# One sort moved in two programs: where a graph-attention kernel ranks its third group of rows and takes the group's lists

## The chip, the cores and the metric

The kernel runs on one core of one Trainium2 chip. The metric is the device time of one execution in microseconds (us). Before the change the median of three runs is 667.64 us (665.69 to 668.14). The profiled execution took 669.35 us, of which the profile's span covers 667.6.

## The reference, cut to what matters

One layer of graph attention over 4096 rows of 256 values, with 8 heads. The adjacency matrix is 4096 x 4096 integers and has few ones: each row attends to its neighbours only.

```
q, k, v = h @ Wq.T + bq, h @ Wk.T + bk, h @ Wv.T + bv
scores  = where(mask == 0, -1e9, q . k / sqrt(32))     # mask = adj + identity
ctx     = softmax(scores) . v
h1      = layer_norm(h + ctx @ Wo.T + bo)
h2      = layer_norm(h1 + relu(h1 @ W1.T + b1) @ W2.T + b2)
```

## The kernel before

**Lists instead of a dense matrix.** The rows stand in 32 tiles of 128. For each tile ScalarE casts the adjacency rows, TensorE packs their bits into words, and VectorE reads the columns of the ones out of the words (`list_rows`). So each row gets a list of its neighbours. A gather per list place then fetches the neighbours' keys and values into a ring in SBUF (`fetch`, lines 534 to 546), issued by GpSimd.

**Sorting.** A tile needs as many gathers as its longest list has places. So the rows of a group of tiles are sorted by the length of their lists before they are gathered. There are three groups (10, 10 and 12 tiles). The third group goes through these pieces, each on one engine:

- `class_rows` (VectorE, line 841) notes each row's length class, and `count_classes` (TensorE) and `spread_totals` (VectorE, line 857) count the classes;
- `place_rows` (TensorE, line 1169) sums up where each row goes, into a bank of PSUM;
- `rank_rows` (VectorE, line 863) makes each row's rank from it, and `turns` (line 878) builds two large operands from the ranks, at lines 885 and 888;
- `turn_lists` (TensorE, line 1178) multiplies them, 12 matmuls of 216 columns in fp32, which is 24 records in the trace. It waits for both operands (`turned_to`);
- `take_lists` (VectorE, line 892) copies the sorted lists out of PSUM, and signals `rec_made`; `hold` (line 898) makes a mask from them. Gathers of the group wait for `rec_made`.

**Steps.** After the projections every engine runs a loop over steps n, written out by hand. The engines have no scheduler: each works off its own list in order, and semaphores hold it where it needs another's result. On VectorE a step (line 1022) is: `variance` or `mean_shift` of the layer norms, `first_sum(n - 3)`, `score_rows(n)` (lines 957 to 964), pieces of the sort, `gain_out`, `sum_values(n - 1)` (lines 974 to 985), whose last instruction writes `ctx`. On TensorE a step (line 1280) is: `turn_ctx(n - 2)` (line 1214), half of the first feed-forward matrix `ff1` (1244) in odd steps, `ff2` (1258) of the unit's first tile in even steps, `project_ctx(n - 2)` (1221 and 1223), the other half of `ff1`, `turn_h1` (1234) in even steps, `sort_ended`, and `ff2` of the second tile. On GpSimd a step is: `inverse_root` (line 554), `scatter` of finished rows (line 560), and the gathers that a table (`fetches`) gives the step.

**The third group's steps.** `sort_step` puts its classes in step 14. `place_rows` stands at the end of TensorE's step 15, `rank_rows` and `turns` in VectorE's step 16 behind `score_rows(16)`, `turn_lists` at the end of TensorE's step 16, and `take_lists` and `hold` in VectorE's step 17 behind `first_sum(14)`. `LISTED` tells the table of gathers from which step on a group's lists can be used.

**Who waits for whom here.** The first gather of tile 20, the third group's first, waits for `rec_made` and for `ctx` of tile 16, whose place in the ring it takes (line 538). `first_sum(n)` on VectorE waits for `project_ctx(n)` on TensorE. ScalarE's `keep_y`, `square_y`, `copy_h1b` of a unit stand ahead of the next step's `weigh` (line 618), for which `sum_values` waits.

Of the kernel before, what the change touches and what calls it, by code (L numbers as in the profile page):

```python
# [5 lines left out]
def graph_attention_kernel(nc, x, xT, adj, wqT, wkT, wvT, woT, w1T, w2T,  # L6
# [49 lines left out]
    group_of = [g for g in range(NG) for s in ORDER[g]]  # L56
    cap = [SLOTS[g][s] for g in range(NG) for s in ORDER[g]]

    LISTED = (0, 7, 17)
    RU = 42  # L60
    GB = 6
    ring_at, ring_after, gathers, gather_step = [], [], [], []
    for n in range(T):
# [8 lines left out]
        free = ring_after[n] + 1  # L72
        step = max(n - 4, min(n - 2, free + (free >= 4 and free % 2 == 0)), LISTED[group_of[n]])
        gather_step.append(max(step, gather_step[-1]) if n else 0)
# [31 lines left out]
    QUICK = 8  # L106
# [10 lines left out]
    sort_step = {list_step[FIRST[g] + SIZE[g] - 2]: g for g in range(1, NG)}  # L117
# [26 lines left out]
    with ctx:  # L144
# [617 lines left out]
        def _(dve):  # L762
# [11 lines left out]
            def link(ins):  # L774
                after(mark(ins))
# [87 lines left out]
            def rank_rows(g):  # L863

                z = SIZE[g]
                dve.wait_ge(places_ps, g + 1)
                dve.wait_ge(classed, g + 1)
                link(nc.vector.tensor_tensor(placed[:, 0:NCOL[g]], in_class[:, 0:NCOL[g]], sort_bank(g)[1], ALU.mult))
                link(nc.vector.tensor_reduce(rank[:, 0:z], placed[:, 0:NCOL[g]].rearrange("p (c t) -> p t c", c=CLASSES),
                                             AX.X, ALU.add))  # L870
                link(nc.vector.tensor_copy(rank_i[:, 0:z], rank[:, 0:z]))
                mark(nc.vector.tensor_scalar(rank_p[:, 0, 0:z], rank_i[:, 0:z], P - 1, None, ALU.bitwise_and))
                link(nc.vector.tensor_scalar(rank_p[:, 1, 0:z], rank_i[:, 0:z], 7, None, ALU.arith_shift_right))
                link(nc.vector.tensor_copy(place_of[:, :, 0:z], rank_p[:, :, 0:z]))
                link(nc.vector.tensor_tensor(in_tile[:, 0:z, 0:z], slot_no[:, 0:z].unsqueeze(1).to_broadcast([P, z, z]),
                                             place_of[:, 1, 0:z].unsqueeze(2).to_broadcast([P, z, z]), ALU.is_equal))

            def turns(g):

                z = SIZE[g]  # L880
                if g == 0:
                    dve.wait_ge(ring_cleared, 1)
                if g == 2:
                    dve.wait_ge(adj_cast, 2 * T)
                nc.vector.tensor_tensor(to_place[g], place_no[:, :].unsqueeze(1).to_broadcast([P, z, P]),
                                        place_of[:, 0, 0:z].unsqueeze(2).to_broadcast([P, z, P]), ALU.is_equal)\
                    .then_inc(turned_to, 1)
                nc.vector.tensor_tensor(to_tile[g], rec_list[:, 0:z, :].unsqueeze(2).to_broadcast([P, z, z, REC]),
                                        in_tile[:, 0:z, 0:z].unsqueeze(3).to_broadcast([P, z, z, REC]), ALU.mult)\
                    .then_inc(turned_to, 1)  # L890

            def take_lists(g):
                z = SIZE[g]
                dve.wait_ge(turned, g + 1)
                nc.vector.tensor_copy(rec[:, FIRST[g]:FIRST[g] + z, :].rearrange("p s w -> p (s w)"), sort_bank(g)[2])\
                    .then_inc(rec_made, 1)

            def hold(g):

                z = SIZE[g]  # L900
                t0, t1 = FIRST[g], FIRST[g] + z
                dve.wait_ge(rec_made, g + 1)
                link(nc.vector.tensor_tensor(held_to[:, t0:t1, :], slot_no[:, 0:S].unsqueeze(1).to_broadcast([P, z, S]),
                                             rec[:, t0:t1, S + 1:S + 2].to_broadcast([P, z, S]), ALU.is_lt))
                nc.vector.tensor_scalar(held_to[:, t0:t1, :], held_to[:, t0:t1, :], 2 * BIG, -BIG, ALU.mult,
                                        ALU.add).then_inc(held_ready, 1)
# [115 lines left out]
            for n in range(STEPS):  # L1022
                if n == FLAG_STEP + 2:
                    raise_flag()
                if (w := half_of(n, 5, NW)) is not None:
                    variance(w)
                if (w := half_of(n, 6, NW)) is not None:
                    mean_shift(w)
                if exists(n - 3):
                    first_sum(n - 3)  # L1030
                if (g := sort_step.get(n - 3)) is not None and n - 2 >= QUICK:
                    take_lists(g)
                    hold(g)
                for t in cleared_in(n):
                    clear_diagonal(t)
                if exists(n):
                    score_rows(n)
                for t in listed_in(n):
                    end = list_rows(t)
                if n in sort_step:  # L1040
                    after(end)
                    class_rows(sort_step[n])
                if (g := sort_step.get(n - 1)) is not None:
                    spread_totals(g)
                    if n < QUICK:
                        rank_rows(g)
                        turns(g)
                if (g := sort_step.get(n - 2)) is not None and n - 1 >= QUICK:
                    rank_rows(g)
                    turns(g)  # L1050
                if n == FLAG_STEP:
                    flag_bad_rows()
                for u, k in outs_at(n):
                    gain_out(u, k)
                if exists(n - 1):
                    sum_values(n - 1)
                if (g := sort_step.get(n - 1)) is not None and n < QUICK:
                    take_lists(g)
                    hold(g)

            def dense():
                seen = [0]
# [63 lines left out]
        def _(pe):  # L1126
# [51 lines left out]
            def turn_lists(g):  # L1178

                z = SIZE[g]  # L1180
                pe.wait_ge(turned_to, 2 * (g + 1))
                for t in range(z):
                    ins = nc.tensor.matmul(sort_bank(g)[2], to_place[g][:, t, :], to_tile[g][:, t, :, :].rearrange("p s w -> p (s w)"),  # L1183
                                           start=t == 0, stop=t == z - 1)
                ins.then_inc(turned, 1)
# [79 lines left out]
            def sort_begun(n):  # L1265

                if (g := sort_step.get(n - 1)) is not None:
                    count_classes(g)
                    if n < QUICK:
                        place_rows(g)  # L1270
                        turn_lists(g)

            def sort_ended(n):
                if n >= QUICK:
                    if (g := sort_step.get(n - 1)) is not None:
                        place_rows(g)
                    if (g := sort_step.get(n - 2)) is not None and n - 1 >= QUICK:
                        turn_lists(g)

            for n in range(STEPS):  # L1280
                if exists(n - 2):
# [114 lines left out]
```

## Time and profile before

| | before |
|---|---|
| median of the runs shown | 667.64 us |
| profiled execution | 669.35 us |
| its span | 667.6 us |
| TensorE, VectorE busy | 77%, 72% of the span |
| GpSimd, ScalarE busy | 54%, 48% |
| chain that ended last | VectorE 46%, TensorE 23%, DMA 10%, issue 9%, GpSimd 7% |
| mean granted clock of TensorE | 0.887 |

PE is TensorE, PEld its weight loads, DVE VectorE, ACT ScalarE, POOL GpSimd. The busy shares are means over stages. In the first 140 us the adjacency rows come in and the projections are made. From there to about 575 us the steps run, and from 575 us on TensorE works off the last feed-forward units. The sort of the third group stands between 371 and 414 us.

### The profile page before, as it was taken

To read this page: it belongs to the slowest core of one execution; us is meant where nothing else is said; L and a number is where in the kernel's file an instruction comes from. 1 tells how busy PE (TensorE), PEld (TensorE's weight loads), DVE (VectorE), ACT (ScalarE), POOL (GpSimd) and SP (SyncE) were. 2 spreads that over 40 slices of the span, in tenths; PEclk is the share of its full clock that TensorE was granted. 3 is DMA by queue.
4 is the path that set the end of the run, shared out by engine and by line. 5 is a ranking of instruction groups with operands and counts; after the bars stand their busy time and mean duration, and the time that the engine had idled before them with its cause. 6 is when DMAs were issued, how large, how long until landed. Compare 5 with 4: busy or idle time off the path is not lost.

```text
span 667.6 us, 8453 instructions
## 1 busy us (share of the span) xinstructions
PE 513.3 (77%) x2354; PEld 390.6 (59%) x2354; DVE 480.8 (72%) x1150; ACT 319.8 (48%) x673; POOL 362.8 (54%) x389
## 2 busy tenths in 40 slices
PE   2899999806554379885969688999999776899990
PEld 1556655504332267663757567777787565787880
DVE  7565547639798978999849998999765979851112
ACT  1433443415664345764683431565655542646541
POOL 6412212157724558563774188788888888531123
PEclk9999999867856688897997888999999987999995
DMA  7999999999999656876882045445552354300001
GB/s 245 374 402 415 411 411 414 399 402 340 413 410 386 247 169 237 303 279 216 332 238 73 7 129 161 139 132 156 179 163 83 89 157 123 103 17 17 17 18 48
DMA packets 49136, 147.78 MB, mean 221 GB/s; under 512 B 13054, under 2 KB 24076, under 8 KB 40896
## 3 DMA queue, kind: packets, MB, share of 16 engines
q0 software_dynamic: 23792, 71.94, 32.1%
q1 hardware_dynamic: 25296, 75.26, 29.8%
q8 instruction: 22, 0.36, 0.2%
q14 instruction: 26, 0.21, 0.1%
HBM read 141.32 MB, written 20.97 MB: 243 GB/s over the span
## 4 chain that ended last, share of the span: by engine, by line
DVE 46%; PE 23%; DMA 10%; issue 9%; POOL 7%; ACT 3%; SPq 1%; POOLq 1%; DVEq 0%; ACTq 0%
DMA adj_i_sb<-in_adj 7%; DVE score L958 7%; DVE ring L957 7%; DVE ring L977 6%; PE bank L1258 5%; PE bank L1244 5%; DVE ring L981 4%; POOL ring L544 4%; PE bank L1135 3%; PE bank L1153 3%; PE bank L1183 2%; DVE words_left L802 2%; DMA ring<-rec_scratch,rec 1%; DVE words L806 1%; PE bank L1137 1%
## 5 line engine op out<-in xcount | busy, mean ns | idle before, releaser
L544 POOL DMA_INDIRECT ring<-rec_scratch,rec x172 | 207.2, 1205 | 52.2 <-issue 51.9
L604 ACT ACTIVATE adj_b_sb<-adj_i_sb 128x2048 bf16<-128x2048 int32 x64 | 121.9, 1906 | 94.2 <-DMA adj_i_sb<-in_adj 90.3
L1244 PE MATMUL bank<-h1T,w_sb 128*128 128x256 f32 x512 | 126.8, 401 | 13.8 <-ACT uT L678 13.8
L1258 PE MATMUL bank<-w_sb,uT 128*128 128x256 f32 x512 | 120.1, 389 | 3.5 <-ACT uT L678 3.4
L1244 PEld LDWEIGHTS bank<-h1T,w_sb 128*128 128x128 f32 x512 | 101.5, 203 | 32.0 <-issue 17.4
L1258 PEld LDWEIGHTS bank<-w_sb,uT 128*128 128x128 f32 x512 | 97.3, 195 | 18.8 <-ACT uT L678 6.1
L1153 PE MATMUL bank<-adj_b_sb,bit_diag 128*128 128x256 bf16 x512 | 78.7, 317 | 26.9 <-DVE adj_b_sb L793 21.6
L678 ACT ACTIVATE uT<-bank,cols 128x256 f32<-128x256 f32 x128 | 58.3, 474 | 73.4 <-PE bank L1244 73.3
L540 POOL DMA_INDIRECT ring<-rec_scratch,rec x32 | 50.2, 1568 | 66.3 <-issue 50.4
L1153 PEld LDWEIGHTS bank<-adj_b_sb,bit_diag 128*128 128x128 bf16 x512 | 56.9, 113 | 45.1 <-issue 23.9
L1135 PE MATMUL bank<-early,ring 128*128 128x512 f32 x128 | 63.8, 623 | 15.7 <-DMA early<-in_bv 11.7
L560 POOL DMA_INDIRECT out_h<-y_sb,rec x32 | 45.7, 1428 | 48.1 <-DVE shift L1011 29.9
L957 DVE TENSOR_TENSOR ring<-ring 128x1280 f32<-128x1280 f32 (+6 forms) x32 | 59.2, 1851 | 8.6 <-DMA ring<-rec_scratch,rec 8.6
L1214 PE MATMUL bank<-ident,ctx 128*128 128x128 f32 x64 | 15.2, 324 | 64.7 <-DVE ctx L985 64.7
L977 DVE TENSOR_TENSOR ring<-ring,weight 128x1280 f32<-128x1280 f32 (+6 forms) x32 | 59.5, 1861 | 1.1
L958 DVE TENSOR_REDUCE score<-ring 128x40 f32<-128x1280 f32 (+6 forms) x32 | 59.3, 1853 | 1.1
L1214 PEld LDWEIGHTS bank<-ident,ctx 128*128 128x128 f32 x64 | 8.1, 157 | 70.3 <-DVE ctx L985 69.7
L981 DVE TENSOR_TENSOR ring<-ring 128x512 f32<-128x512 f32 (+4 forms) x60 | 46.8, 781 | 2.1
L640 ACT ACTIVATE y_sb<-bank 128x256 f32<-128x256 f32 x32 | 12.2, 381 | 67.6 <-PE bank L1261 67.6
L1135 PEld LDWEIGHTS bank<-early,ring 128*128 128x128 f32 x128 | 24.1, 197 | 34.6 <-issue 19.6
L554 POOL TENSOR_TENSOR rstd<-var,neg_half 128x4 f32<-128x4 f32 (+1 forms) x19 | 20.0, 1052 | 39.1 <-DVE var L1003 38.8
L1223 PE MATMUL bank<-wo_sb,attT 128*128 128x256 f32 x128 | 39.0, 430 | 0.0
(145 smaller groups left out, 706.6 us busy)
## 6 DMA issues: line engine op xcount, KB each, us to landing
adj_i_sb<-in_adj SPq DMA_DIRECT2D x64, 1024.0 KB, 9.4
rec_scratch<-y_sb POOLq DMA_DIRECT2D x12, 384.0 KB, 7.0
ring<-in_xT SPq DMA_DIRECT2D x32, 128.0 KB, 11.7
rec_scratch<-uT POOLq DMA_DIRECT2D x10, 384.0 KB, 8.1
rec_scratch<-ring POOLq DMA_DIRECT2D x10, 384.0 KB, 7.3
ring<-rec_scratch,rec POOLq DMA_INDIRECT x204, 5.0
rec_scratch<-in_x POOLq DMA_DIRECT2D x8, 384.0 KB, 9.3
w_sb<-in_w1T SPq DMA_DIRECT2D x1, 1024.0 KB, 12.1
```

Source lines behind the costliest of these rows:

```text
L540: pool.indirect_dma_start(ring[:, u:u + 2, :].rearrange("p u n -> p (u n)"), None, rec_dram, bass.IndirectOffsetOnAxis(rec[:, s, S:S + 1], 0),
L544: pool.indirect_dma_start(ring[:, u + 2 + i, :], None, kv_rows, bass.IndirectOffsetOnAxis(rec[:, s, i:i + 1], 0), bounds_check=2 * N - 1, ...
L604: nc.scalar.activation(adj_b_sb[:, i % BB, :], adj_i_sb[:, i % AB, :], ACT.Square, accum_out=row_sum[:, t, half:half + 1]).then_inc(adj_ca ...
L678: nc.scalar.activation(uT[:, f, :], ff1_ps_at(u, f), ACT.Relu, bias=b1_sb[:, f:f + 1])\
L957: link(nc.vector.tensor_tensor(keys, keys, ring[:, u, D:2 * D].unsqueeze(1).to_broadcast([P, c + 1, D]), ALU.mult))
L958: link(nc.vector.tensor_reduce(score[:, 0:c + 1, :], keys.rearrange("p c (h d) -> p c h d", h=H), AX.X, ALU.add))
L977: link(nc.vector.tensor_tensor(by_head, by_head, w.unsqueeze(3).to_broadcast([P, c + 1, H, DK]), ALU.mult))
L981: link(nc.vector.tensor_tensor(values[:, 0:half, :], values[:, 0:half, :], values[:, left - half:left, :], ALU.add))
L1135: nc.tensor.matmul(bank[j % 2][:, :], rows[:, k, :], wkv_sb[:, k, :], start=k == 0, stop=k == KD - 1)
L1153: ins = nc.tensor.matmul(words_ps(t), bit_diag[:, a, :], adj_b_sb[:, i % BB, c * B:(c + 1) * B], start=half == 0 and c == 0, stop=False)
L1244: ins = nc.tensor.matmul(ff1_ps_at(u, f), w1_sb[:, k, f * P:(f + 1) * P], h1T[:, k, :], start=k == 0, stop=k == KD - 1)
L1258: nc.tensor.matmul(ff2_bank(u, i)[:, 0:D], uT[:, f, i * P:(i + 1) * P], w2_sb[:, f, :], start=f == 0, stop=False)
```

## The change

The order of the third group's sort changes in two programs. In VectorE's, `rank_rows` and `turns` stand at the end of step 15 instead of in the middle of step 16, and `take_lists` and `hold` in the middle of step 16 instead of at the start of step 17. In TensorE's, `turn_lists` stands in `sort_begun(16)`, which is behind `turn_ctx(14)` and ahead of `ff2` of step 16, instead of in `sort_ended(16)`. The groups 0 and 1 keep their places. `LISTED` of the third group goes from 17 to 16; the table of gathers that comes out of it is the same, entry for entry. ScalarE's, GpSimd's and SyncE's programs are the same instructions in the same order.

```diff
-    LISTED = (0, 7, 17)
+    LISTED = (0, 7, 16)
...
@@ VectorE's step n
                 if exists(n - 3):
                     first_sum(n - 3)
-                if (g := sort_step.get(n - 3)) is not None and n - 2 >= QUICK:
-                    take_lists(g)
-                    hold(g)
...
                 if (g := sort_step.get(n - 2)) is not None and n - 1 >= QUICK:
-                    rank_rows(g)
-                    turns(g)
+                    take_lists(g)
+                    hold(g)
...
                 if exists(n - 1):
                     sum_values(n - 1)
-                if (g := sort_step.get(n - 1)) is not None and n < QUICK:
-                    take_lists(g)
-                    hold(g)
+                if (g := sort_step.get(n - 1)) is not None:
+                    if n < QUICK:
+                        take_lists(g)
+                        hold(g)
+                    else:
+                        rank_rows(g)
+                        turns(g)
...
@@ TensorE's sort_begun and sort_ended
                     if n < QUICK:
                         place_rows(g)
                         turn_lists(g)
+                if (g := sort_step.get(n - 2)) is not None and n - 1 >= QUICK:
+                    turn_lists(g)
...
                     if (g := sort_step.get(n - 1)) is not None:
                         place_rows(g)
-                    if (g := sort_step.get(n - 2)) is not None and n - 1 >= QUICK:
-                        turn_lists(g)
```

On VectorE, at the end of step 15 (L985 writes `ctx` of tile 14, L1011 and L993 open step 16, L957 to L964 are `score_rows(16)`, and L868 and L869 begin `rank_rows`):

```order
 L985 TENSOR_TENSOR ctx<-ring 128x256
-L1011 SCALAR_TENSOR_TENSOR shift<-sums,rstd 128x4
-L993 SCALAR_TENSOR_TENSOR early,sums<-bank,early 128x256
-L957 TENSOR_TENSOR ring<-ring 128x6x256
-L958 TENSOR_REDUCE score<-ring 128x48
-L960 TENSOR_TENSOR score<-score,held_to 128x40
-L962 TENSOR_REDUCE top<-score 128x8
-L964 TENSOR_TENSOR below<-score,top 128x48
 L868 TENSOR_TENSOR placed<-in_class,bank 128x192
 L869 TENSOR_REDUCE rank<-placed 128x12
```

The ranks no longer stand behind `mean_shift`, `first_sum(13)` and `score_rows(16)`, but ahead of them.

Also on VectorE, behind `score_rows(16)` (L895 is `take_lists`, L903 and L905 are `hold`, L1018 and L1020 `gain_out`, L974 begins `sum_values(15)`):

```order
+L962 TENSOR_REDUCE top<-score 128x8
+L964 TENSOR_TENSOR below<-score,top 128x48
 L895 CAST rec<-bank 128x216
 L903 TENSOR_TENSOR held_to<-slot_no,rec 128x192
 L905 TENSOR_SCALAR held_to<-held_to 128x192
+L1018 TENSOR_TENSOR y_sb<-y_sb,g_sb 128x256
+L1020 TENSOR_TENSOR y_sb<-y_sb,be_sb 128x256
+L974 TENSOR_REDUCE den<-weight 128x8
```

The lists are taken straight behind `score_rows(16)`, with `gain_out` and `sum_values(15)` behind them; before, those two stood between the turn's operands and the taking.

On TensorE, step 16 before (`turn_ctx`, `ff2` of the first tile, `project_ctx`, `turn_h1`, `turn_lists`, `ff2` of the second tile):

```order
L1214 MATMUL bank<-ident,ctx 128x128 x2
L1258 MATMUL bank<-w_sb,uT 128x256 x8
L1261 MATMUL bank<-ident,h1bT 128x128 x2
L1221 MATMUL bank<-bo_sb,ones_row 128x256
L1223 MATMUL bank<-wo_sb,attT 128x256 x2
L1234 MATMUL bank<-ident,early 128x128 x4
L1183 MATMUL bank<-adj_i_sb 128x216 x12
L1258 MATMUL bank<-w_sb,uT 128x256 x8
```

and now, where the line numbers from 1078 on are one higher:

```order
L1215 MATMUL bank<-ident,ctx 128x128 x2
L1184 MATMUL bank<-adj_i_sb 128x216 x12
L1259 MATMUL bank<-w_sb,uT 128x256 x8
L1262 MATMUL bank<-ident,h1bT 128x128 x2
L1222 MATMUL bank<-bo_sb,ones_row 128x256
L1224 MATMUL bank<-wo_sb,attT 128x256 x2
L1235 MATMUL bank<-ident,early 128x128 x4
L1259 MATMUL bank<-w_sb,uT 128x256 x8
```

`ff2`, `project_ctx(14)` and `turn_h1(5)` stood ahead of the lists' turn and now stand behind it.

## Rows read from the trace of the kernel before

**Rows 1.** GpSimd in order of time (start us, us, engine line op)

```profile
402.87 1.92 POOL L544 DMA_INDIRECT ring<-rec_scratch,rec  x1 [0.30 <-issue]
...
414.21 3.13 POOL L554 TENSOR_TENSOR rstd<-var,neg_half 128x4 f32<-128x4 f32 x1
...
423.99 1.14 POOL L544 DMA_INDIRECT ring<-rec_scratch,rec  x1 [0.30 <-issue]
425.57 1.85 POOL L540 DMA_INDIRECT ring<-rec_scratch,rec  x1 [0.43 <-issue]
427.72 1.00 POOL L544 DMA_INDIRECT ring<-rec_scratch,rec  x1 [0.30 <-issue]
```

**Rows 2.** VectorE in order of time, behind the sort

```profile
468.62 0.15 DVE L923 TENSOR_SCALAR bad_int<-bank 1x1 int32<-1x1 f32 x1 [1.17 <-PE bank L1308]
470.28 0.16 DVE L1011 SCALAR_TENSOR_TENSOR shift<-sums,rstd 128x4 f32<-128x4 f32 x1 [1.52 <-POOL rstd L554]
```

**Rows 3.** VectorE in order of time, steps 15 to 17

```profile
395.59 0.15 DVE L1011 SCALAR_TENSOR_TENSOR shift<-sums,rstd 128x4 f32<-128x4 f32 x1
...
400.21 0.35 DVE L868 TENSOR_TENSOR placed<-in_class,bank 128x192 f32<-128x192 bf16 x1
...
403.84 2.85 DVE L888 TENSOR_TENSOR adj_i_sb<-rec_list,in_tile 128x2592 f32<-128x2592 f32 x1
406.61 0.42 DVE L1018 TENSOR_TENSOR y_sb<-y_sb,g_sb 128x256 f32<-128x256 f32 x1
...
410.55 0.42 DVE L993 SCALAR_TENSOR_TENSOR early<-bank,early 128x256 f32<-128x256 f32 x1
...
413.11 0.38 DVE L895 CAST rec<-bank 128x216 uint32<-128x216 f32 x1 [2.14 <-PE bank L1183]
...
414.16 2.27 DVE L957 TENSOR_TENSOR ring<-ring 128x2048 f32<-128x2048 f32 x1
...
424.30 0.43 DVE L985 TENSOR_TENSOR ctx<-ring 128x256 f32<-128x256 f32 x1
```

**Rows 4.** TensorE in order of time, steps 15 to 18

```profile
392.51 0.43 PE L1174 MATMUL bank<-earlier,total 128*128 128x192 bf16 x2
395.72 0.44 PE L1214 MATMUL bank<-ident,ctx 128*128 128x128 f32 x2 [2.78 <-DVE ctx L985]
...
406.74 6.33 PE L1183 MATMUL bank<-adj_i_sb 128*128 128x216 f32 x24 [2.87 <-DVE adj_i_sb L888]
...
416.81 0.38 PE L1214 MATMUL bank<-ident,ctx 128*128 128x128 f32 x2
...
422.38 1.13 PE L1223 MATMUL bank<-wo_sb,attT 128*128 128x256 f32 x4
...
427.53 3.72 PE L1258 MATMUL bank<-w_sb,uT 128*128 128x256 f32 x16 [0.35 <-ACT uT L678]
...
433.22 0.60 PE L1234 MATMUL bank<-ident,early 128*128 128x128 f32 x4
...
437.56 0.38 PE L1214 MATMUL bank<-ident,ctx 128*128 128x128 f32 x2
```

**Rows 5.** Windows behind TensorE's idle times (the number behind POOL's is the granted clock)

```profile
350.90:361.20 10.30, 10.25 (x28) 7.42 (x29) 9.72 (x33) 2.52 (x6) 4.94 (x4) 0.59 0.36 106
380.10:387.40 7.30, 7.25 (x21) 5.52 (x21) 7.02 (x16) 2.59 (x7) 5.48 (x5) 0.55 0.48 147
395.70:401.20 5.50, 5.48 (x19) 4.52 (x20) 5.29 (x11) 2.16 (x6) 4.58 (x4) 0.69 0.50 146
406.70:412.90 6.20, 6.16 (x24) 5.94 (x25) 4.07 (x11) 0.00 (x0) 4.95 (x5) 0.72 0.44 109
```

**Rows 6.** TensorE's two longer idle times, in order of time

```profile
350.95 2.05 PE L1244 MATMUL bank<-h1T,w_sb 128*128 128x256 f32 x4 [5.61 <-ACT uT L678]
...
380.15 0.69 PE L1214 MATMUL bank<-ident,ctx 128*128 128x128 f32 x2 [5.04 <-DVE ctx L985]
```

**Rows 7.** Busy time in the 43 us behind tile 20's first gather (columns as rows 5)

```profile
427.00:470.00 43.00, 40.34 (x193) 32.63 (x192) 38.85 (x74) 24.95 (x72) 35.73 (x27) 1.00 0.54 158
```

## The prediction

> **What bounds the kernel now.** I read first the chain that ended last and the busy shares (the table above): VectorE carries 46% of the chain, TensorE 23%, and neither is busy all the time, so the place decides. Then each engine in order of time around the sort, and last the windows with the granted clock. The reader is to see three things.
>
> First, from 381 us on GpSimd issues gathers, scatters and inverse roots without a pause. Down to 574 us every gap there is about 0.30 us or less, what two issues have between them anyway, but for one [rows 1]. Second, behind the sort VectorE waits for GpSimd, not the other way round: `mean_shift` of step 22 stood 1.52 us for the inverse root, with 1.17 us for the flag's sum just ahead [rows 2]. So a microsecond saved on VectorE alone is lost again at 470 us; what counts is when GpSimd gets on. Third, there is one place between 381 and 470 us where GpSimd itself waits. Tile 20's first gather, the third group's first, starts at 425.57 with a gap of 0.43 instead of 0.30 us [rows 1]. It needs `ctx` of tile 16, which VectorE ends at 424.30 + 0.43 = 424.73 [rows 3]; the same step from `ctx` to gather is about 0.84 us. So here both programs meet within 0.13 us. GpSimd gains at most 0.13 us if VectorE comes sooner, and loses nearly all of it if VectorE comes later. The lists themselves are ready long before: `take_lists` starts at 413.11 [rows 3], 12 us ahead.
>
> The question is therefore only: when does VectorE end `ctx` of tile 16?
>
> **The change, part by part.** No instruction is added or removed, and GpSimd's table of gathers is the same, so LISTED costs and brings nothing. On VectorE, from 395.59 to that `ctx`, there are 424.73 - 395.59 = 29.14 us, 2.14 of them the wait for the lists' turn [rows 3]: 27.00 us of work. The change can remove the 2.14 us, and must not put another wait in its place.
>
> *VectorE's part.* The ranks and operands take 406.61 - 400.21 = 6.40 us, `mean_shift`, `first_sum(13)` and `score_rows(16)` take 400.21 - 395.59 = 4.62 us [rows 3]. The ranks start at 395.59 now. They need the places, which TensorE ended at 392.51 + 0.43 = 392.94 [rows 4]: no new wait. The second operand is done at 403.84 + 2.85 = 406.69 before [rows 3], so 402.07 now. VectorE reaches `take_lists` at 395.59 + 6.40 + 4.62 = 406.61.
>
> *TensorE's part.* Before, its idle time from 392.94 was filled at 395.72 with 0.44 us of `turn_ctx` and then with `ff2` and `project_ctx(14)`, and the turn followed at 406.74 [rows 4]. Now behind `turn_ctx` (ended 396.16) stands the turn, and TensorE is idle until the operands come, 402.12: two idle times of 2.78 and 2.87 us become one of 2.78 and one of 5.96 us. Then come the turn, `ff2` of the first tile and `project_ctx(14)`. At full clock the turn is 6.20 us x 0.72 = 4.46 us [rows 5], and the same `ff2` and `project_ctx` two steps later took 433.22 - 427.53 = 5.69 us, with the granted clock at full [rows 4].
>
> *The clock.* Behind an idle time TensorE runs for a while at its lower level, 1.2 instead of 2.4 GHz. What that costs is the window's length times what is missing of the clock: 5.50 x 0.31 = 1.7 us behind the idle time of 2.78, 6.20 x 0.28 = 1.7 behind 2.87, but 7.30 x 0.45 = 3.3 us behind 5.04 and 10.30 x 0.41 = 4.2 us behind 5.61 [rows 4 to 6]. For 5.96 us I take the mean of the two longer ones, 3.75 us; the ends are 1.7 and 4.2.
>
> *The sum.* VectorE now waits twice: at `take_lists` for the turn, and at `first_sum(14)` for `project_ctx(14)`, which stood ahead of the turn and now stands behind it. The later one decides. Without waits VectorE would be at `first_sum(14)` at 406.61 + 1.05 (`take_lists` and `hold`, 414.16 - 413.11) + 3.94 (410.55 - 406.61) = 411.60 [rows 3]. TensorE delivers at 402.12 + 4.46 + 5.69 + 3.75 = 416.02. The waits are 4.42 us together where 2.14 stood: `ctx` of tile 16 comes 2.28 us later, the gather of tile 20 by 2.28 - 0.13 = 2.15 us. At the ends of the clock's cost it is +0.1 and +2.6 us.
>
> Does GpSimd have the time anyway? Its own readiness was 423.99 + 1.14 + 0.30 = 425.43 [rows 1], and `ctx` plus 0.84 is 427.85 now. Its inverse root of step 17 follows VectorE's `variance(6)`, which comes at about 414.8 to 415.7 instead of 410.5; GpSimd was there at 414.21, but stood 3.13 us in that instruction, where an unhindered instruction takes about 1.0 [rows 1]; the excess is there because VectorE's L957 began at 414.16 and ran to 416.43 [rows 3]. Delayed by one it mostly loses the other. I count GpSimd ready at about 425.7 and its wait for `ctx` as the one that decides.
>
> The Trainium skill ("SBUF — State Buffer", section "Who interferes with whom") says that a VectorE instruction with two inputs in SBUF contends with a GpSimd instruction that reads SBUF, and infers that the making of descriptors is spared. The inverse root's 3.13 us agrees with the first. The gather at 402.87, 1.92 us long, speaks against the second. By the page's inference GpSimd would be ready sooner still, and the sum would be the same.
>
> Behind 427 us VectorE and GpSimd are as far apart as before, both some 2.2 us later, so the rest repeats. The sum is made within one execution of 669.35 us; it goes as a difference onto the median: 667.64 + 2.15 = 669.8 us.
>
> **The rivals.**
>
> *A, the forecast:* the new waits are 3.0 to 5.0 us; +1.0 to +2.7 us, 669.8 us.
>
> *B, the turn costs what the short idle times cost:* the clock's loss is 1.7 us; the waits are 2.4 us where 2.14 stood: +0.1 us, 667.8 us. For it: there is one cold start less than before (the operands and `ff2` share it). Against it: both rows behind idle times of over 5 us show 3.3 and more. The Trainium skill ("TensorE: Matmul & The Clock Gate", section "What's actually happening") says that the throttled state is the default and that activity releases it; by that alone a start costs the same however long the idle time was, which is this rival. The trace here agrees on the two levels, and does not on the equal price.
>
> *C, TensorE stays behind:* it is slower by more than the sum. TensorE reaches `turn_ctx(15)` at 416.02 + 4.34 (437.56 - 433.22) = 420.36 instead of 416.81 [rows 4], 3.55 us later, and has hardly a pause until 470 us, while VectorE is 2.28 later. The 1.27 us between them must be covered by slack. `project_ctx(15)` ended at 422.38 + 1.13 = 423.51 and was wanted at 424.73 [rows 3, 4]: 1.22 us, just not enough. The flag's sum let VectorE go at 468.62, and the inverse root only at 470.28 [rows 2]: 1.66 us, just enough. If ScalarE's own work between adds some tenths, TensorE's delay reaches GpSimd whole: +3.55 us, 671.2 us, and 671.6 with the clock's dearer end. It decides from the point where TensorE falls more than 1.66 us behind VectorE.
>
> *D, GpSimd's stalls are drawn anew:* in the 43 us behind tile 20's first gather, GpSimd is busy for 35.73 us with 27 instructions [rows 7], where 27 unhindered ones of 1.0 us [rows 1] would be 27.0; 8.7 us are stalls behind VectorE's long instructions. If the two programs come to stand otherwise to each other, up to two thirds of it go, or a third more comes: 667.64 + 2.15 - 5.8 = 664.0 us, or 667.64 + 2.15 + 2.9 = 672.7 us. For it: each stall hangs on tenths. Against it: both are shifted by the same wait.
>
> **How the numbers follow.** A change within 0.5%, that is 664.3 to 671.0 us, can't be told from none. A has 0.47, B 0.21, C 0.20, D 0.12. A alone lies within 0.5% but for a tail of 0.05 above 671.0; B within; C mostly above (0.16); D goes each way with 0.05, rest within. Slower by over 0.5%: 0.05 + 0.16 + 0.04 = 0.25. Faster: 0.07, from D. Same: 0.68. The range takes in B with the runs' own spread below it, and C above: 666.0 to 672.2 us; A's own is 668.6 to 671.
>
> **What would show it.** VectorE's ranks begin at about 395.6 without a wait. TensorE is idle from 396.2 to 402.1 and then grants a clock of about 0.5 for its turn, which takes 7.5 us or more instead of 6.33. `take_lists` waits 3 us or so for the turn, `first_sum(14)` about 0.7 to 1 us for TensorE's L1224. Tile 20's first gather starts at about 427.7 instead of 425.57, and its gap is over 1 us. The prediction is wrong if that gather starts before 426 us, if the turn runs at full clock, or if GpSimd's gap there is 0.30 us while the end has moved.

## The result, and the profile after

The changed kernel takes 669.71 us (median of 8 runs, 668.45 to 671.94), the kernel before 667.26 us in the same comparison: a ratio of 1.0037, 95% interval 1.0020 to 1.0054, so 2.5 us slower (1.3 to 3.6). A second comparison gave 1.0018 (1.0004 to 1.0032), 1.2 us. The forecast was +2.15 us.

The spans of two executions differ by the loading stage too, so they are no good measure of 2 us: the profiled span is 668.0 us after and 667.6 before, and in two executions of the changed kernel the same gather of tile 17 starts at 379.85 and at 377.30 us. What can be compared is the time from a common event. I take GpSimd's first gather of tile 17, which stands ahead of everything that the change moves, waits for `ctx` of tile 13, and begins the stretch without pauses. It is this row of the kernel before (start us, us, engine line op, idle time before it):

```profile
381.04 1.47 POOL L540 DMA_INDIRECT ring<-rec_scratch,rec  x1 [17.01 <-issue]
```

and this one of the changed kernel, followed in the same view by what answers to [rows 1]:

```profile
379.85 1.47 POOL L540 DMA_INDIRECT ring<-rec_scratch,rec  x1 [17.02 <-issue]
...
396.63 2.40 POOL L544 DMA_INDIRECT ring<-rec_scratch,rec  x1 [0.30 <-issue]
...
414.07 1.04 POOL L554 TENSOR_TENSOR rstd<-var,neg_half 128x4 f32<-128x4 f32 x1
...
422.08 2.09 POOL L544 DMA_INDIRECT ring<-rec_scratch,rec  x1 [0.30 <-issue]
426.05 1.85 POOL L540 DMA_INDIRECT ring<-rec_scratch,rec  x1 [1.88 <-issue]
```

The last row is tile 20's first gather. Its gap was 0.43 us and is 1.88 us. Counted from tile 17's gather it starts at 46.20 us instead of 44.53: 1.67 us later. At GpSimd's last gather 1.59 us of it are there. That is all the loss that the traces show; it lies inside both measured intervals.

VectorE of the changed kernel in order of time, what answers to [rows 3]:

```profile
400.84 0.15 DVE L1011 SCALAR_TENSOR_TENSOR shift<-sums,rstd 128x4 f32<-128x4 f32 x1
...
408.10 0.38 DVE L895 CAST rec<-bank 128x216 uint32<-128x216 f32 x1 [2.55 <-PE bank L1184]
...
414.28 0.42 DVE L993 SCALAR_TENSOR_TENSOR early<-bank,early 128x256 f32<-128x256 f32 x1 [1.16 <-PE bank L1235]
...
424.78 0.42 DVE L985 TENSOR_TENSOR ctx<-ring 128x256 f32<-128x256 f32 x1
```

Where one wait of 2.14 us stood there are two, 2.55 and 1.16 us, 3.71 together. The releaser of the second is not what the prediction named: L1235 is `turn_h1`, not `project_ctx`.

TensorE of the changed kernel, what answers to [rows 4]:

```profile
394.53 0.44 PE L1215 MATMUL bank<-ident,ctx 128*128 128x128 f32 x2 [2.78 <-DVE ctx L985]
400.98 7.08 PE L1184 MATMUL bank<-adj_i_sb 128*128 128x216 f32 x24 [6.01 <-DVE adj_i_sb L888]
407.89 3.62 PE L1259 MATMUL bank<-w_sb,uT 128*128 128x256 f32 x16
...
412.51 1.13 PE L1224 MATMUL bank<-wo_sb,attT 128*128 128x256 f32 x4
413.48 0.60 PE L1235 MATMUL bank<-ident,early 128*128 128x128 f32 x4
...
417.81 0.38 PE L1215 MATMUL bank<-ident,ctx 128*128 128x128 f32 x2
```

The idle time is 6.01 us where 2.87 stood, the turn takes 7.08 us where it took 6.33, and `ff2`, `project_ctx(14)` and `turn_h1(5)` follow it. The windows of the turn and of what follows, and the 43 us behind tile 20's gather (columns as in [rows 5]; the number behind POOL's is the granted clock):

```profile
400.98:407.89 6.91, 6.91 (x24) 6.56 (x25) 4.43 (x8) 1.58 (x4) 5.67 (x5) 0.64 0.59 171
407.89:413.50 5.61, 5.61 (x28) 4.59 (x28) 4.76 (x12) 1.07 (x4) 4.42 (x4) 1.00 0.60 168
427.50:470.50 43.00, 40.34 (x193) 32.55 (x192) 38.80 (x74) 24.92 (x73) 35.74 (x27) 1.00 0.54 157
```

The clock is 0.64 in the turn and full behind it: 0.50, the lower of its two levels, from 400.98 to 405.00 us and 1.00 from 406.50 us on. In the last window GpSimd is busy for 35.74 us with 27 instructions, where [rows 7] has 35.73. This alone says little: GpSimd has no pauses there but the gaps, so that a window of 43 us is full whatever stalls are in it (`ranks_alone`, below, has other ones and 35.84 us). Better is the time from tile 20's first gather to the last: 147.47 us, and 147.55 before. The stalls behind the sort are the same ones.

### The profile page after: what moved, and what is told of

Same layout as the page of the kernel before. It is cut to its first block, busy times and chain, and to the rows that moved or that the text cites. A ratio compares the mean times of both kernels' runs of the same rounds, so it can differ in the third digit from the quotient of the medians.

```text
span 668.0 us, 8453 instructions
## 1 busy us (share of the span) xinstructions
PE 515.2 (77%) x2354; PEld 392.0 (59%) x2354; DVE 480.3 (72%) x1150; ACT 320.1 (48%) x673; POOL 362.7 (54%) x389
## 4 chain that ended last, share of the span: by engine, by line
DVE 44%; PE 25%; issue 10%; DMA 9%; POOL 7%; ACT 3%; POOLq 1%; DVEq 0%; SPq 0%; ACTq 0%
DVE score L958 6%; DVE ring L957 6%; PE bank L1259 6%; DVE ring L977 5%; DMA adj_i_sb<-in_adj 5%; PE bank L1245 5%; DVE ring L981 4%; POOL ring L544 4%; PE bank L1136 3%; PE bank L1154 3%; PE bank L1184 2%; DMA ring<-in_xT 2%; PE bank L1138 2%; DVE ring L777 2%; DVE words_left L802 1%
## 5 line engine op out<-in xcount | busy, mean ns | idle before, releaser
L957 DVE TENSOR_TENSOR ring<-ring 128x1280 f32<-128x1280 f32 (+6 forms) x32 | 59.2, 1852 | 9.5 <-DMA ring<-rec_scratch,rec 9.5
L977 DVE TENSOR_TENSOR ring<-ring,weight 128x1280 f32<-128x1280 f32 (+6 forms) x32 | 59.5, 1860 | 1.1
L958 DVE TENSOR_REDUCE score<-ring 128x40 f32<-128x1280 f32 (+6 forms) x32 | 59.3, 1853 | 1.1
L554 POOL TENSOR_TENSOR rstd<-var,neg_half 128x4 f32<-128x4 f32 (+1 forms) x19 | 17.9, 943 | 39.0 <-DVE var L1003 38.8
```

The costliest lines, as they stand in the source:

```text
L957: link(nc.vector.tensor_tensor(keys, keys, ring[:, u, D:2 * D].unsqueeze(1).to_broadcast([P, c + 1, D]), ALU.mult))
L958: link(nc.vector.tensor_reduce(score[:, 0:c + 1, :], keys.rearrange("p c (h d) -> p c h d", h=H), AX.X, ALU.add))
L977: link(nc.vector.tensor_tensor(by_head, by_head, w.unsqueeze(3).to_broadcast([P, c + 1, H, DK]), ALU.mult))
```

## The experiments

Nine other kernels were run, and the changed one again, each compared with the kernel before on its own chip. The table has what the traces gave. "Waits" are VectorE's at `take_lists` and at `first_sum(14)`, but for the last row, whose second is at `sum_values(16)`. The columns behind it count from tile 17's first gather: the end of `ctx` of tile 16 on VectorE, the start of tile 20's first gather, and the start of GpSimd's last gather.

| kernel | time against before (95%) | waits | ctx(16) | gather 20 | last gather |
|---|---|---|---|---|---|
| before | | 2.14 + 0 | 43.69 | 44.53 | 192.08 |
| changed | 1.0037 (1.0020 to 1.0054) | 2.55 + 1.16 | 45.35 | 46.20 | 193.67 |
| changed_again | 1.0018 (1.0004 to 1.0032) | 2.43 + 1.02 | 45.25 | 46.09 | 193.72 |
| ranks_alone | 0.9982 (0.9969 to 0.9995) | 0 + 0 | 41.33 | 45.64 | 191.70 |
| turn_alone | 1.0097 (1.0078 to 1.0117) | 0 + 8.80 | 50.30 | 51.15 | 198.72 |
| turn_behind | 0.9995 (0.9977 to 1.0013) | 2.54 + 0 | 44.08 | 44.91 | 192.52 |
| filled | 1.0009 (0.9992 to 1.0026) | 0 + 1.22 | 42.93 | 45.92 | 192.59 |
| project_first | 0.9999 (0.9987 to 1.0012) | 2.40 + 0 | 44.19 | 45.03 | 192.59 |
| skip_changed | 1.0028 (1.0011 to 1.0045) | 2.41 + 1.01 | 45.24 | 46.08 | 193.65 |
| skip_ranks | 0.9987 (0.9971 to 1.0002) | 0 + 0 | 41.35 | 44.36 | 191.13 |
| project_second | 1.0029 (1.0017 to 1.0041) | 2.44 + 1.03 | 45.26 | 46.10 | 194.04 |
| both_second | 1.0036 (1.0022 to 1.0051) | 2.61 + 1.45 | 45.58 | 46.42 | 194.53 |

From GpSimd's last gather to its last scatter it is 85.3 us in every one of these kernels (277.36 - 192.08 before, 278.95 - 193.67 after), so the last column moves the end one to one.

### The two parts apart

`ranks_alone` has VectorE's ranks early and leaves the turn and the taking of the lists:

```diff
@@ VectorE's step n, against before
-                if (g := sort_step.get(n - 2)) is not None and n - 1 >= QUICK:
-                    rank_rows(g)
-                    turns(g)
...
-                if (g := sort_step.get(n - 1)) is not None and n < QUICK:
-                    take_lists(g)
-                    hold(g)
+                if (g := sort_step.get(n - 1)) is not None:
+                    if n < QUICK:
+                        take_lists(g)
+                        hold(g)
+                    else:
+                        rank_rows(g)
+                        turns(g)
```

> One part alone: VectorE's ranks and operands at the end of step 15, the turn and the taking of the lists where they were. My theory (GpSimd sets the pace from 381 us on and waits only for ctx of tile 16): TensorE is no longer idle for 2.87 us ahead of the turn, VectorE's wait of 2.14 us for the turn goes to 0, ctx of tile 16 comes about 2.1 us sooner after ctx of tile 13, and still the time falls by no more than 0.1 to 0.5 us, since GpSimd is only 0.13 us away from its own readiness. Rival 1 (VectorE sets the pace): the time falls by about 2.1 us. Rival 2 (GpSimd's stalls are drawn anew, since VectorE stands 2 us otherwise to it up to step 22): anything from -3 to +3 us, and the busy time of GpSimd's 27 instructions behind tile 20's first gather moves by the same from 35.7 us.

`turn_alone` has only the changed kernel's `turn_lists` in `sort_begun(16)`:

```diff
@@ TensorE's sort_begun, against before
+                if (g := sort_step.get(n - 2)) is not None and n - 1 >= QUICK:
+                    turn_lists(g)
...
@@ TensorE's sort_ended
-                    if (g := sort_step.get(n - 2)) is not None and n - 1 >= QUICK:
-                        turn_lists(g)
```

> The other part alone: the turn stands ahead of ff2 and project_ctx(14) on TensorE, VectorE's program as before the change. My theory (project_ctx(14) behind the turn holds first_sum(14), and so ctx of tile 16 and GpSimd): TensorE is idle from 396 to about 406.7, the turn takes 7 us or more, first_sum(14) waits until about 419.3 instead of starting at 410.55; ctx of tile 16 comes 6.5 us later and the time rises by 6.4 us (5 to 8). Rival (only the taking of the lists counts, which comes at about the old time): within 1 us of before.

`turn_behind` is the other way round, the changed kernel with that edit taken back:

> The changed kernel with TensorE's program as before the change: VectorE ranks and takes early, but the turn stands behind ff2, project_ctx(14) and turn_h1. My theory: TensorE has no idle time ahead of the turn and starts it about 23.5 us after GpSimd's gather of tile 17, as in the kernel with the ranks alone; it ends at about 28.0; VectorE, which wants the lists at 25.7, waits about 2.4 us there and nowhere else, so ctx of tile 16 comes 0.2 to 0.4 us later than before the change: the time is within 0.5 us of before. Rival (VectorE's early taking is what costs, not the order on TensorE): as the changed kernel, 1.5 us and more over before.

The turn alone, VectorE of that kernel in order of time:

```profile
407.33 0.16 DVE L1003 TENSOR_SCALAR var<-squares 128x4 f32<-128x4 f32 x1
416.30 0.42 DVE L993 SCALAR_TENSOR_TENSOR early<-bank,early 128x256 f32<-128x256 f32 x1 [8.80 <-PE bank L1234]
416.65 0.38 DVE L895 CAST rec<-bank 128x216 uint32<-128x216 f32 x1
```

One wait of 8.80 us; `ctx` of tile 16 is 6.61 us later than before, tile 20's gather 6.62, the last gather 6.64, and the measured time 0.97% or 6.5 us. What VectorE loses there arrives at the end undiminished. The time lies inside the 5 to 8 us expected.

The ranks alone, VectorE and then TensorE:

```profile
408.34 0.16 DVE L1003 TENSOR_SCALAR var<-squares 128x4 f32<-128x4 f32 x1
408.41 0.42 DVE L993 SCALAR_TENSOR_TENSOR early<-bank,early 128x256 f32<-128x256 f32 x1
408.75 0.08 DVE L993 DVE_READ_ACCUMULATOR early<-bank,early 128x1 f32 x1
408.75 0.38 DVE L895 CAST rec<-bank 128x216 uint32<-128x216 f32 x1
```

```profile
402.06 0.66 PE L1235 MATMUL bank<-ident,early 128*128 128x128 f32 x4 [0.71 <-ACT early L656]
402.55 4.55 PE L1184 MATMUL bank<-adj_i_sb 128*128 128x216 f32 x24
```

No wait is left on VectorE, and the turn takes 4.55 us since TensorE comes to it from work (the granted clock from its start at 402.55 to 406.94 is 1.00). `ctx` of tile 16 is 2.36 us sooner than before, but tile 20's gather is 1.11 us later, with a gap of 0.30:

```profile
424.67 1.00 POOL L540 DMA_INDIRECT ring<-rec_scratch,rec  x1 [0.30 <-issue]
```

GpSimd was not ready, because its own stalls in the stretch fell otherwise. The time fell by 0.18% or 1.2 us (0.3 to 2.1). By the last gather 0.4 us of it are explained; the rest is inside the interval. So 2.36 us gained on VectorE bring a sixth (by the trace) to a half (by the time) of that, while 6.6 us lost cost 6.6. The theory's 0.1 to 0.5 us agree with the trace, but its reason does not: it took GpSimd's readiness as fixed, 0.13 us ahead of the gather, and this readiness moved. The theory's rival 2 comes nearer. Its sign, the busy time of 27 instructions, is blind to this (35.84 against 35.73 us, in a window that is always full); from tile 20's first gather to the last it is 146.06 instead of 147.55 us.

With `turn_behind` the early taking waits 2.54 us and nothing else, and the time is that of before. VectorE's half of the change costs nothing that can be measured (0.9977 to 1.0013); it is the turn's place on TensorE that costs.

### What GpSimd waits for

`skip_changed` and `skip_ranks` leave out one gather (the last list place of tile 19), in the changed kernel and in `ranks_alone`. It stands ahead of tile 20's first gather.

```diff
-        gathers.append((gathers[n - GB] if n >= GB else 0) + 16 * (cap[n] + 1))
+        gathers.append((gathers[n - GB] if n >= GB else 0) + 16 * (cap[n] + 1 - (n == 19)))
...
                 for tile, i in fetches.get(n, ()):
-                    fetch(tile, i)
+                    if (tile, i) != (19, 5):
+                        fetch(tile, i)
```

> The changed kernel without one gather: the last list place of tile 19 isn't fetched (its ring place keeps what lay there). It is one GpSimd instruction of about 1.3 us with its gap, ahead of tile 20's first gather. My theory (in the changed kernel GpSimd waits 1.58 us there for ctx of tile 16): nothing is gained, GpSimd's gap ahead of tile 20's first gather grows by about 1.3 us to 3.2 us, and the time is that of the changed kernel within 0.4 us. Rival (GpSimd's own work sets the pace there too): 1.3 us under the changed kernel.

> The kernel with the ranks alone moved, without the same one gather of tile 19. My theory (there ctx of tile 16 is ready 3.5 us before GpSimd gets to tile 20, so GpSimd's own work sets the pace): tile 20's first gather comes 1.3 us sooner, 44.3 us after tile 17's instead of 45.6, and the time falls by 0.5 to 2 us against the kernel with the ranks alone, since GpSimd's stalls behind it are drawn anew too. Rival (VectorE sets the pace): no difference.

GpSimd of `skip_changed` in order of time:

```profile
419.61 1.00 POOL L544 DMA_INDIRECT ring<-rec_scratch,rec  x1 [0.30 <-issue]
424.88 1.85 POOL L540 DMA_INDIRECT ring<-rec_scratch,rec  x1 [4.27 <-issue]
```

The gap grew from 1.88 to 4.27 us, by the 2.09 us that the missing gather had taken with its stall, plus 0.30; the 3.2 us expected had counted a gather without a stall. The gather of tile 20 stayed at 46.08 us and the last at 193.65, and the median is 670.01 us where the changed kernel has 669.73 beside it: in the changed kernel GpSimd's work in this stretch does not count, `ctx` of tile 16 does. In `skip_ranks` tile 20's gather came 1.28 us sooner with a gap of 0.30; there GpSimd's own work sets the pace. Of the 1.28 us, 0.57 were left at the last gather, and the time (0.9987 against 0.9982) shows no gain, which I had put at 0.5 to 2 us; with intervals of some 0.9 us to each side, 0.57 us can't be seen in it. What was lost of the 1.28 us lies in the stalls behind, which are other ones as soon as GpSimd stands otherwise to VectorE.

### The clock

`filled` has work of no use in the idle time:

```diff
+                    pe.wait_ge(h1bT_ready, (n - 6) // 2 * KD)
+                    for _ in range(26):
+                        nc.tensor.matmul(bank[2][:, 0:256], bit_diag[:, A, :], word_no[:, :], start=True, stop=True)
                     turn_lists(g)
```

> The changed kernel with 26 matmuls of no use (bf16, 256 columns, into a bank that is free then) ahead of the turn, so that TensorE is busy where it was idle for 6.0 us. My theory (a loss of clock behind the idle time is 2.4 us of the 3.7 us that VectorE now waits): the turn takes about 4.6 instead of 7.1 us, VectorE waits under 1.5 us in all, ctx of tile 16 comes at least as soon as before the change, and the time is within 0.5 us of before, 1.5 to 2.4 us under the changed kernel. Rival (the order on TensorE costs it, whatever the clock): as the changed kernel, +1.5 us or more over before.

TensorE of that kernel, and the turn's window:

```profile
394.60 4.67 PE L1276 MATMUL bank<-word_no,bit_diag 128*128 128x256 bf16 x26
400.77 4.65 PE L1184 MATMUL bank<-adj_i_sb 128*128 128x216 f32 x24 [1.51 <-DVE adj_i_sb L888]
```

```profile
400.77:405.40 4.63, 4.63 (x25) 4.63 (x26) 4.43 (x8) 1.59 (x4) 3.72 (x4) 1.00 0.55 156
```

The turn runs at full clock and takes 4.65 us instead of 7.08. VectorE's wait for the lists is gone, `ctx` of tile 16 is 2.42 us sooner than in the changed kernel and the last gather 1.08 us; the time is 0.09% over before, where the changed kernel had 0.37% and 0.18%. That the turn's clock costs is shown; how much of the time it is, only roughly, since GpSimd was ready 1.3 us later here than in the changed kernel (45.92 against 422.08 + 2.09 + 0.30 - 379.85 = 44.62) and ate the rest. The 1.5 to 2.4 us that I had expected against the changed kernel are not in the trace, which has 1.08.

### Which piece behind the turn holds first_sum(14)

`project_first` moves `project_ctx(14)` into the idle time:

```diff
                 if (g := sort_step.get(n - 2)) is not None and n - 1 >= QUICK:
+                    project_ctx(n - 2)
                     turn_lists(g)
...
-                if exists(n - 2):
+                if exists(n - 2) and (n - 2 not in sort_step or n < 10):
                     project_ctx(n - 2)
```

> The changed kernel with project_ctx(14) ahead of the turn instead of behind ff2, in TensorE's idle time. My theory: first_sum(14) waits no more (1.16 us in the changed kernel), only take_lists still waits for the turn, 2.0 to 2.6 us; ctx of tile 16 comes 1.2 us sooner than in the changed kernel and 0 to 0.5 us later than before the change; the time is 0 to 0.5 us over before. Rival (the wait at take_lists takes up the other): no gain on the changed kernel, +1.6 us and more over before.

The second wait is gone, as expected, and the time is that of before (0.9999); the last gather is still 0.51 us later than before. But this fits two readings: with 1.6 us of work taken from behind the turn, `turn_h1(5)` comes sooner too. `project_second` and `both_second` tell them apart: the same two edits with `project_ctx(14)` behind `turn_lists(g)`, and then with `turn_h1(5)` right behind that.

> The changed kernel with project_ctx(14) straight behind the turn and ahead of ff2; turn_h1(5) stays behind ff2. Theory 1 (first_sum(14) waits in the changed kernel for turn_h1(5), whose end frees the buffer that it writes, not for project_ctx(14)): nothing changes, first_sum(14) still starts 34.3 to 34.5 us after tile 17's gather, with a wait of 1.0 to 1.2 us, and the time is that of the changed kernel, 1 to 2.5 us over before. Theory 2, that of my prediction (project_ctx(14) holds it): the wait goes to 0, and the time falls by about 1.1 us against the changed kernel.

> As the last one, with turn_h1(5) too ahead of ff2. Theory 1: first_sum(14) waits no more, only take_lists does (2.4 us, against 2.14 us before the change); tile 20's first gather comes about 45.0 us after tile 17's, and the time is 0 to 0.5 us over before. Theory 3 (ff2 itself or the bank that it writes holds first_sum): as the changed kernel.

TensorE of `project_second` in order of time:

```profile
406.89 1.13 PE L1224 MATMUL bank<-wo_sb,attT 128*128 128x256 f32 x4
407.85 3.62 PE L1259 MATMUL bank<-w_sb,uT 128*128 128x256 f32 x16
411.31 0.61 PE L1262 MATMUL bank<-ident,h1bT 128*128 128x128 f32 x4
411.75 0.60 PE L1235 MATMUL bank<-ident,early 128*128 128x128 f32 x4
```

and its VectorE:

```profile
412.56 0.42 DVE L993 SCALAR_TENSOR_TENSOR early<-bank,early 128x256 f32<-128x256 f32 x1 [1.03 <-PE bank L1235]
```

`project_ctx(14)` is done at 408.02, and `first_sum(14)` still starts at 412.56, 0.21 us behind the end of `turn_h1(5)` at 412.35. In the changed kernel it is 414.28 - (413.48 + 0.60) = 0.20 us, in `turn_alone` it is L1234 that is named. So `turn_h1(5)` holds it: `first_sum(14)` writes the buffer of unit 5's rows again (`wait(dve, h1T_ps, u - 1)`, line 991), and these must have been turned.

This kernel's last gather is 0.37 us later than the changed kernel's (194.04 against 193.67), though tile 20's first gather is not (46.10 against 46.20). Its VectorE and GpSimd there:

```profile
444.03 0.43 DVE L993 SCALAR_TENSOR_TENSOR early<-bank,early 128x256 f32<-128x256 f32 x1 [0.30 <-PE bank L1224]
```

```profile
444.54 2.74 POOL L544 DMA_INDIRECT ring<-rec_scratch,rec  x1 [0.30 <-issue]
```

`first_sum(17)` waits 0.30 us for `project_ctx(17)`, and the gather that stalls behind VectorE's next instruction takes 2.74 us instead of 2.35. In `both_second` it is 0.37 and 2.81 us. There TensorE's delay reaches GpSimd.

In `both_second` the wait at `first_sum(14)` is gone, and the time is no better. VectorE of that kernel:

```profile
412.58 0.42 DVE L993 SCALAR_TENSOR_TENSOR early<-bank,early 128x256 f32<-128x256 f32 x1
...
420.69 0.24 DVE L974 TENSOR_REDUCE den<-weight 128x8 f32<-128x48 f32 x1 [1.45 <-ACT weight L618]
```

and its TensorE:

```profile
409.62 3.62 PE L1259 MATMUL bank<-w_sb,uT 128*128 128x256 f32 x16
413.08 0.61 PE L1262 MATMUL bank<-ident,h1bT 128*128 128x128 f32 x4
414.34 3.69 PE L1259 MATMUL bank<-w_sb,uT 128*128 128x256 f32 x16 [0.66 <-ACT y_sb L640]
```

The two `ff2` now follow each other directly, and the second waits 0.66 us until ScalarE has copied the first out of the bank. ScalarE's `weigh(16)` stands behind the copy of the second, and VectorE waits 1.45 us for it. My expectation of 0 to 0.5 us over before was wrong: I had counted the wait that goes, and not the one behind it. Tile 20's first gather came at 46.42 us instead of the 45.0 expected.

### The changed kernel again

> The changed kernel once more, for a second trace and a comparison on the same chip as the others: the wait at take_lists is 2.0 to 3.5 us, at first_sum(14) 1.0 to 1.3 us, tile 20's first gather comes 46 to 47 us after tile 17's, the granted clock of the turn is 0.6 to 0.75, and the time is 1.5 to 2.5 us over before.

The trace repeats the first within 0.15 us: waits of 2.43 and 1.02, the gather at 46.09. The time, 0.18% or 1.2 us over, is under the 1.5 to 2.5 us that I had written down. Both traces say +1.6 us at the last gather, which lies in both intervals.

## Why the prediction was right, and where it was not

**The number: right, and in part by luck.** 669.8 us was forecast and 669.71 measured, but the second comparison gave +1.2 us where the first gave +2.5, and the traces give +1.6. The agreement with +2.15 is closer than the runs' spread allows to claim, and two errors in the sum stood against each other, as told below.

**The place that decides: right.** Tile 20's first gather, held by `ctx` of tile 16, was named as the one point where GpSimd waits [rows 1]. The gap went from 0.43 to 1.88 us, and `ctx` to gather stayed at 0.85 us. `turn_alone` showed that a loss there arrives whole; `skip_changed` that GpSimd's work there doesn't count in the changed kernel; `ranks_alone` that a gain there is mostly lost. The step "a microsecond saved on VectorE alone is lost again" holds for the larger part, not for all.

**VectorE's work: right.** It reached `take_lists` at 408.10 - 2.55 = 405.55, which is 25.70 us after tile 17's gather, against 406.61 - 381.04 = 25.57 forecast.

**The clock's cost: mis-sized.** The prediction took 3.75 us, from two idle times of over 5 us [rows 5, 6], and let it grow with the idle time. Measured are 6.91 x 0.36 = 2.5 us behind 6.01 us; the turn took 7.08 us and not the 7.5 or more that was given as a sign. Against `filled` it is the same by another way: 7.08 - 4.65 = 2.4 us. `turn_alone` has the longest idle time, 10.57 us, and the smallest cost behind any idle time of over 5 us. TensorE's turn there, and its window:

```profile
403.60 6.48 PE L1183 MATMUL bank<-adj_i_sb 128*128 128x216 f32 x24 [10.57 <-DVE adj_i_sb L888]
```

```profile
403.60:410.00 6.40, 6.40 (x25) 6.17 (x26) 3.69 (x9) 0.00 (x0) 4.91 (x5) 0.71 0.42 107
```

6.40 x 0.29 = 1.9 us. In `project_first` the turn takes 6.93 us behind only 2.32 us of idle time, 2.3 us more than in `filled`. So the cost does not grow with the idle time; the bounds of 1.7 and 4.2 us held. What sets it between them no run here shows. The Trainium skill ("TensorE: Matmul & The Clock Gate", section "What's actually happening") says that the throttled state is the default and that activity releases it; the equal price of every start is what the prediction made of this as rival B. The traces agree in so far as the length of the idle time does not set the cost, and do not agree on an equal price, with 1.7 to 4.2 us. B's 1.7 us is 0.8 us off the measured 2.5, the mean taken 1.25.

**What the second wait is for: wrong.** The sum let `first_sum(14)` go at the end of `project_ctx(14)`. `project_second` shows that `turn_h1(5)` holds it, which ends 0.4 us later, and the semaphore's way is 0.2 us more. With the measured clock the sum would have been 0.67 + 2.5 = 3.2 us of waits; with `turn_h1` it is 3.8, and 3.71 is in the trace. So two errors stood against each other: 1.25 us too much for the clock, 0.6 us too little for the order. The forecast of 4.42 us of waits became 3.71, and +2.15 us at the gather became +1.67.

**GpSimd's readiness: right.** 425.7 was forecast, 44.66 us after tile 17's gather; it was 44.62. The sum came out, its parts did so only in part. The inverse root came later and lost its stall, as forecast (1.04 instead of 3.13 us), but not because of `variance(6)`, which was done 0.95 us before it: gathers ahead of it had been stalled, the one at 399.34 for 2.46 us where its counterpart took 1.01. Behind it the gather at 422.08 took 2.09 us where [rows 1] has 1.14.

**The rest repeats: right.** From tile 20's gather to the last it is 147.55 us before, 147.47 after, 147.57 with the turn alone. Where VectorE keeps its distance to GpSimd, the stalls are the same; where it doesn't, they are not (146.06 with the ranks alone). Rival D was real, but needs another distance. In `project_second` and `both_second` the stretch is longer, 147.94 and 148.11 us, by rival C.

**Rival C** did not come about in the changed kernel, but it was near. The flag's sum, which it had as its limit, let VectorE go at 469.63, and the inverse root at 470.73:

```profile
469.63 0.15 DVE L923 TENSOR_SCALAR bad_int<-bank 1x1 int32<-1x1 f32 x1 [1.72 <-PE bank L1309]
470.73 0.16 DVE L1011 SCALAR_TENSOR_TENSOR shift<-sums,rstd 128x4 f32<-128x4 f32 x1 [0.96 <-POOL rstd L554]
```

TensorE had fallen behind VectorE there, and of the slack of 1.66 us 1.1 us was left. The narrowest place was another one, which the prediction did not look at: `first_sum(17)` behind `project_ctx(17)`. TensorE and VectorE of the changed kernel:

```profile
444.13 1.13 PE L1224 MATMUL bank<-wo_sb,attT 128*128 128x256 f32 x4
```

```profile
445.37 0.41 DVE L993 SCALAR_TENSOR_TENSOR early<-bank,early 128x256 f32<-128x256 f32 x1
```

VectorE starts 0.11 us behind TensorE's end. In `project_second`, where it waits, it starts 0.04 us behind it (444.03 against 442.86 + 1.13). So some 0.07 us of slack was left, and in `project_second` and `both_second` rival C came true at this place with about half a microsecond. In `both_second` a relative of it came besides, through ScalarE.

**The chances.** Rival D was given 0.05 each way outside the 0.5%, but the totals count 0.04 above and 0.07 below; by the parts it would be 0.26 slower, 0.05 faster and 0.69 the same.

## What to carry to other kernels

Moving a piece of work sooner in an engine's fixed order moves everything that it passes later: list what is now behind it, and for each the next reader and the next writer of its buffers, not only its result. If the piece's operands are not ready at the new place, the engine stands idle there, and for TensorE the start at a lower granted clock comes on top (0.64 in the turn here). Look for the one event at which the pacing engine waits for this one: time lost ahead of it arrived whole here, time gained ahead of it was mostly lost again. Of this change only the early ranks (`ranks_alone`) were faster than before by the time (0.9982, 0.9969 to 0.9995), and the trace accounts for 0.4 us of that; with the early taking beside them (`turn_behind`) no gain is left.

## What the runs showed of the hardware

A gather issued on GpSimd takes 1.00 us, and more if it starts while VectorE runs a long instruction with two inputs in SBUF: it then ends about 0.9 us behind that instruction. In the kernel before, a gather that started only 0.03 us behind the VectorE instruction's start was not held (L977 at 430.29, the gather at 430.32, 1.00 us), nor was one that started inside a reduction, which has one input (L958 at 527.21 for 4.69 us, the gather at 528.35, 0.99 us). In the changed kernel L888 ran from 398.07 to 400.92, and the gather that started in it ended at 401.80:

```profile
398.07 2.85 DVE L888 TENSOR_TENSOR adj_i_sb<-rec_list,in_tile 128x2592 f32<-128x2592 f32 x1
```

```profile
399.34 2.46 POOL L540 DMA_INDIRECT ring<-rec_scratch,rec  x1 [0.31 <-issue]
```

These stalls repeat to a few hundredths from run to run while the two engines keep their distance, and are other ones when it shifts: with VectorE 2.36 us sooner GpSimd came 1.1 us later to tile 20. That makes changes of under 1 us on VectorE hard to foretell in this kernel.
